# Handing the h8 and z8 work of a windowed attention block from DVE to GpSimd, and copying conv borders by two queues

**Profile.** One profiled execution on the slowest core, in us unless ns is written; L12 is line 12 of the kernel. 1 busy time (PEld: TensorE's weight loads), 2 busy tenths in 40 slices (PEclk: granted clock), 3 DMA queues, 4 the chain that ended last, 5 costly groups with the idle time before them and its releaser, 6 DMA issues. The chain is left out here.

```text
span 1214.4 us, 34644 instructions; the slowest of 8 cores (1203.9 to 1214.4 us)
## 1 busy us (share of the span) xinstructions
PE 853.5 (70%) x13965; PEld 665.0 (55%) x13965; DVE 707.5 (58%) x2412; ACT 646.2 (53%) x1291; POOL 545.8 (45%) x505
## 2 busy tenths in 40 slices
PE   0693489898846089888755368898875627788885
PEld 0663467676634077666643266566653426566663
DVE  0470048889862037888873005889885300389887
ACT  0182048777633037878644006978764400378874
POOL 3141037777743017767752104768773210145543
PEclk9998689889865599989875678989985567799986
DMA  9434511111112721112110641111111163011111
GB/s 288 117 91 70 97 44 52 54 41 61 60 33 49 118 50 54 48 41 61 60 46 27 97 70 54 42 54 61 47 55 53 33 100 67 15 28 42 41 41 53
DMA packets 39012, 76.36 MB, mean 63 GB/s; under 512 B 7168, under 2 KB 36040, under 8 KB 36672
## 3 DMA queue, kind: packets, MB, share of 16 engines
q1 hardware_dynamic: 36673, 59.65, 20.5%
q10 hardware_dynamic: 1152, 9.44, 2.4%
q0 software_dynamic: 1024, 5.01, 2.0%
HBM read 41.55 MB, written 12.58 MB: 45 GB/s over the span
## 5 line engine op out<-in xcount | busy, mean ns | idle before, releaser
L618 ACT ACTIVATE area<-ps 128x384 f32<-128x384 f32 (+4 forms) x449 | 227.4, 548 | 157.3 <-PE ps L589 63.0
L963 POOL TENSOR_TENSOR small<-small,power 128x4 f32<-128x4 f32 x157 | 189.1, 1204 | 196.9 <-DVE small L779 196.3
L618 ACT ACTIVATE kept<-ps 64x256 f32<-64x256 f32 (+3 forms) x384 | 187.8, 489 | 73.2 <-PE ps L573 30.6
L618 ACT ACTIVATE v_own<-ps 128x384 f32<-128x384 f32 (+5 forms) x152 | 81.2, 548 | 235.0 <-PE ps L469 217.8
L869 DVE COPY v_own<-ps 128x476 f32<-128x476 f32 (+2 forms) x29 | 18.8, 649 | 262.6 <-PE ps L469 262.6
L469 PE MATMUL ps<-area,conv_halo 64*64 64x68 f32 (+1 forms) x1536 | 62.3, 235 | 121.4 <-POOLq L996 121.4
L534 PE MATMUL ps<-area,w_s 96*128 96x512 f16 x192 | 82.5, 462 | 59.9 <-DVE area L901 57.2
L469 PEld LDWEIGHTS ps<-area,conv_halo 64*64 64x64 f32 x1536 | 55.7, 142 | 125.2 <-POOLq L996 122.0
L362 PE MATMUL ps<-ident_s,area 128*96 128x128 f32 x357 | 77.9, 358 | 61.5 <-DVE area L785 42.9
L1010 POOL TENSOR_TENSOR area<-area 128x768 f32<-128x768 f32 x64 | 94.9, 1483 | 51.4 <-DVE area L908 51.4
L370 PE MATMUL ps<-wv_s,win 97*64 97x96 f32 x1428 | 98.5, 292 | 25.7 <-ACT win L618 25.6
(11 more groups left out here) (73 smaller groups left out, 1730.4 us busy)
## 6 DMA issues: line engine op xcount, KB each, us to landing
kept<-in_xr SPq DMA_DIRECT2D x93, 192.0 KB, 2.4
area<-v_own SPq DMA_DIRECT2D x96, 151.9 KB, 6.3
area<-in_xw SPq DMA_DIRECT2D x64, 192.0 KB, 2.4
out<-area SPq DMA_DIRECT2D x64, 192.0 KB, 1.9
conv_own<-in_own ACTq DMA_DIRECT2D x4, 1536.0 KB, 17.1
area<-v_own POOLq DMA_DIRECT2D x32, 152.7 KB, 4.1
conv_halo<-in_halo ACTq DMA_DIRECT2D x4, 768.0 KB, 29.5
area<-in_pick SPq DMA_DIRECT2D x1, 480.0 KB
```

Source lines behind the costliest of these rows:

```text
L618: return nc.scalar.activation(o, i, ACT.Copy, scale=scale)
L963: return gp.tensor_tensor(small[:, k, 2, :], small[:, k, 1, :], power[:], ALU.pow)
```

**Old kernel.**

| | us |
|---|---|
| time, median of 3 runs | 1219.96 (1218.73 to 1225.78) |
| time of the profiled execution | 1216.18 |
| its span, slowest core | 1214.4 |
| span of the cores | 1203.9 to 1214.4 |
| busy PE, DVE, ACT, POOL | 853.5, 707.5, 646.2, 545.8 |

**Reference program.**

```python
x = x + conv_block(ln_c(x))      # x: (4, 96, 256, 256) f32
t = tokens(x)                    # (4, 65536, 96)
t = t + ffn(ln_t(t))
# conv_block:
V, QK = Wv @ x + bv, Wqk @ x + bqk
# 8x8 windows of the image rolled by 4, 3 heads of 32, per window:
p = softmax(q * scale @ k.T + bias + mask); out = p @ v
conv = depthwise_5x5(reflect_pad(V)) + bdw
return Wp @ (conv + out) + bp
# ffn, operands rounded to fp8 (5 exponent, 2 mantissa bits), sums to f16:
h = relu(q_acc(q_acc(q8(x) @ q8(W1).T) + q8(b1)));  y = q_acc(q_acc(q8(h) @ q8(W2).T) + q8(b2))
```

**Change tried.**

1. **Borders.** The 24 border copies go by two queues, those of the left half of a block from SyncE and those of the right half from ScalarE, which waits for all values and for the stores of the band before. The 8 corner copies become 16: first those of channels 0 to 23, signalled by themselves, then the rest.
2. **Conv results.** All are stored from PSUM by DVE; before, ScalarE stored every other group.
3. **LayerNorm of t.** Centring and scaling to fp8 (h8) go from DVE to GpSimd. The statistics of t and of x are taken in one pass with one rstd of up to 8 columns in place of two of 4, after the row maximum.
4. **LayerNorm of x.** Normalising beside the steps goes from GpSimd (units below 17, two tensor_tensor) and from DVE and ScalarE (the others) to DVE alone, by four tensor_scalar, one step later than before; turning and values follow one step later, and a band has one step more where a next band exists.
5. **z8.** The fp8 cast of the FFN's inner values goes from DVE to GpSimd.

```diff
-            return STEPS if nxt is None else max(STEPS, units_of(nxt) + 2)
+            return STEPS if nxt is None else max(STEPS, units_of(nxt) + 3)
@@ SyncE: copy_borders(sp, 0); ScalarE at the head of a band: copy_borders(act, 1)
+        def copy_borders(eng, w):
+            for k in range(2):
+                eng.wait_ge(s_st[k], 16 * UN // 2)
+            for c0 in range(0, C, CHUNK):
+                a, n = SLOTS * c0 + NB, SLOTS * CHUNK - NB
+                for to, of, shift in halo_copies(w):
+                    eng.dma_start(view(area, a, 16, (1, n), at=to), view(v_own, PAD + a + shift, 16, (1, n), at=of)
+                                  ).then_inc(s_halo[c0 // CHUNK], 16)
@@ TensorE
-                    if g == 0:
-                        pe.wait_ge(s_corners, 1)
+                    if g == 0 or c0 <= CHUNK <= c0 + n:
+                        pe.wait_ge(s_corners, 2 if g else 1)
...
-                    if in_range(n - 1, nxt):
-                        u = n - 1
...
+                    if in_range(n - 2, nxt):
+                        pe.wait_ge(s_xn, n - 1)
                         free(6)
-                        turn(u, 6, nxt)
+                        turn(n - 2, 6, nxt)
@@ DVE, conv stage
-                    if g % 2:
-                        dve.wait_ge(s_cv[1], g // 2 + 1)
+                    dve.wait_ge(s_cv, g + 1)
@@ DVE, step
-                    if c1 is not None:
-                        dve.wait_ge(s_t, c1 + 1)
-                        statistics(t_ring[c1 % T_RING], 3 + c1 % 2, s_tlink, 2 * c1, EPS_TOK, s_tst)
...
+                    sources = []
+                    if c1 is not None:
+                        dve.wait_ge(s_t, c1 + 1)
...
+                        sources.append((0, t_ring[c1 % T_RING], 4))
+                    if in_range(n, nxt):
...
+                        sources.append((4, xin[n % XIN_RING], unit_of(n, nxt)[2]))
+                    if sources:
+                        measure(n % 3, sources, s_link, 2 * measured(n, nxt) - 2, s_stat)
...
-                        v.tensor_tensor(tc, t_ring[c1 % T_RING], meanvar[:, 3 + c1 % 2, :, 0:1].broadcast_to([128, 4, C]),
-                                        ALU.subtract).then_inc(s_tc, 1)
...
-                        v.tensor_tensor(h8[c1 % 2], tc, small[:, 3 + c1 % 2, 2, :].unsqueeze(2).broadcast_to([128, 4, C]),
-                                        ALU.mult, saturate=False).then_inc(s_h8, 1)
...
+                    if in_range(n - 1, nxt):
+                        u = n - 1
+                        dve.wait_ge(s_rl, measured(u, nxt))
...
+                        for t in range(unit_of(u, nxt)[2]):
+                            last = normalise(u, t)
+                        last.then_inc(s_xn, 1)
...
-                        v.tensor_copy(z8[c3 % 2], y, saturate=False).then_inc(s_z8, 1)
@@ GpSimd, corners
-                for to, of, shift in corner_copies():
-                    gp.dma_start(view(area, NB, 4, (1, C * SLOTS - NB), at=to),
-                                 view(v_own, PAD + NB + shift, 4, (1, C * SLOTS - NB), at=of)).then_inc(s_corners_dma, 16)
+                for k, (c0, c1) in enumerate(((0, CHUNK), (CHUNK, C))):
+                    a, n = SLOTS * c0 + NB, SLOTS * (c1 - c0) - NB
+                    for to, of, shift in corner_copies():
+                        gp.dma_start(view(area, a, 4, (1, n), at=to), view(v_own, PAD + a + shift, 4, (1, n), at=of)
+                                     ).then_inc(s_corners_dma[k], 16)
...
-                pool.wait_ge(s_corners_dma, 16 * 8 * (band + 1))
-                pool.sem_inc(s_corners, 1)
+                for k in range(2):
+                    pool.wait_ge(s_corners_dma[k], 16 * 8 * (band + 1))
+                    pool.sem_inc(s_corners, 1)
@@ GpSimd, step: after the subtraction of the row maximum
+                    if c1 is not None or unit:
+                        rstd(n % 3, 4 if c1 is None else 0, 4 + unit, measured(n, nxt))
                     if back is not None:
                         pool.wait_ge(s_oe, back + 1)
                         gp.tensor_tensor(o_s, o_s, conv_tile(back), ALU.add).then_inc(s_oa, 1)
-                    if in_range(n, nxt):
-                        unit_rstd(n)
-                        if n < BY_POOL:
...
-                            gp.tensor_tensor(x_hat, xin[n % XIN_RING][:, 0:t, :],
...
+                    if c1 is not None:
...
+                        gp.tensor_tensor(tc, t_ring[c1 % T_RING], meanvar[:, n % 3, 0:4, 0:1].broadcast_to([128, 4, C]),
+                                         ALU.subtract).then_inc(s_tc, 1)
...
+                        gp.tensor_tensor(h8[c1 % 2], tc, small[:, n % 3, 2, 0:4].unsqueeze(2).broadcast_to([128, 4, C]),
+                                         ALU.mult, saturate=False).then_inc(s_h8, 1)
+                    if c3 is not None:
+                        pool.wait_ge(s_z16, c3 + 1)
+                        if c3 >= 2:
+                            pool.wait_ge(s_f2, c3 - 1)
+                        gp.tensor_copy(z8[c3 % 2], y16[c3 % 2], saturate=False).then_inc(s_z8, 1)
```

More of the change, by code:

```diff
@@ L43 @@
 LAG = 2
-BY_POOL = 17
 STEPS = UN + LAG + 4
@@ L77, in build @@
         table = sb("table", [128, 4, HEADS, 64])
[L78 to L81, removed]
+        stats = sb("stats", [128, 3, 8, 6])
+        meanvar = sb("meanvar", [128, 3, 8, 2])
+        small = sb("small", [128, 3, 3, 8])
+        power, eps = sb("power", [128, 8]), sb("eps", [128, 8])
         def view(t, offset, parts, *dims, at=0):
@@ L157, in build @@
         s_go = {e: sem(f"s_go_{e}") for e in ("pe", "act", "dve", "pool")}
-        s_corners_dma = sem("s_corners_copied")
+        s_corners_dma = [sem(f"s_corners_copied{k}") for k in range(2)]
         s_zt_row = sem("s_zt_row")
@@ L180, in build @@
         s_xres = [sem(f"s_xres{k}") for k in range(2)]
-        s_pr, s_t, s_tst, s_tr, s_h8, s_hp, s_ht = (sem(f"s_{n}") for n in (
-            "projected", "t", "t_statistics", "t_rstd", "h8", "h_turned", "h_stored"))
-        s_tlink, s_tc = sem("s_t_statistics_link"), sem("s_t_centred")
+        s_pr, s_t, s_h8, s_hp, s_ht = (sem(f"s_{n}") for n in (
+            "projected", "t", "h8", "h_turned", "h_stored"))
+        s_tc = sem("s_t_centred")
         s_f1, s_y = sem("s_ffn1"), sem("s_y16")
@@ L259, in channel_groups, with halo_copies @@
             return [(c, min(per, C - c)) for c in range(0, C, per)]
[L263 to L269, removed]
+        def halo_copies(w):
+            own, other, side = 64 * w, 64 * (1 - w), 1 if w else -1
+            yield own, own + LAST_ROWS, -NB
+            yield own + 16, own + FIRST_ROWS, NB
+            yield own + 32, other + OUTER, side
+        def copy_borders(eng, w):
[6 more added lines that the diff above has]
+                                  ).then_inc(s_halo[c0 // CHUNK], 16)
         def corner_copies():
@@ L295, in load_x @@
                 if u >= XIN_RING:
[L296 to L302, removed]
+                    sp.wait_ge(s_xn, u + 1 - XIN_RING)
+                    if not beside:
+                        sp.wait_ge(s_xna, u + 1 - XIN_RING)
                 sp.dma_start(flat(xin[u % XIN_RING]), xr[band * UNITS + u]).then_inc(s_xin[u % XIN_RING], 16)
@@ L320, in body @@
             def body(band, wrap, nxt):
-                for k in range(2):
-                    sp.wait_ge(s_st[k], 16 * UN // 2)
                 sp.wait_ge(s_ve, units_of(wrap))
[L324 to L328, removed]
+                copy_borders(sp, 0)
                 sp.wait_ge(s_arrived, 4)
@@ L337, in body @@
                 for n in range(last_step(nxt)):
-                    if n >= 1 and in_range(n + XIN_RING - 1, nxt):
-                        load_x(band + 1, n + XIN_RING - 1, True)
+                    if n >= 2 and in_range(n + XIN_RING - 2, nxt):
+                        load_x(band + 1, n + XIN_RING - 2, True)
                     load, store = chunks(n + 1)[0], chunks(n)[4]
@@ L471, in from_halo @@
                                       stop=(k == n - 1))
-                    last.then_inc(s_cv[g % 2], 1)
+                    last.then_inc(s_cv, 1)
                 pe.wait_ge(s_mats, 16 * 8)
@@ L481, in body @@
                 pe.wait_ge(s_qk0_e, 1)
-                for e in range(2):
-                    pe.wait_ge(s_ce[e], (len(groups) + 1 - e) // 2)
+                pe.wait_ge(s_ce, len(groups))
                 scores()
@@ L577, in body @@
                         reader[va_bank(n + 1)] = s_vae, n + 2
-                    if in_range(n - 1, nxt):
+                    if in_range(n - 2, nxt):
                         free(5)
-                        values(n - 1, 5, nxt)
-                        reader[5] = s_ve, n
+                        values(n - 2, 5, nxt)
+                        reader[5] = s_ve, n - 1
                     if c4 is not None:
@@ L640, in normal @@
```

(75 more changed lines are left out.)

67 lines of the change are left out of this document (28 added, 39 removed).

**Effect.** The kernel now needs 8.9% less time.

| | before | changed |
|---|---|---|
| median time, us | 1219.53 (1218.73 to 1225.78) | 1112.32 (1110.08 to 1116.45) |
| ratio to before, 95% interval | | 0.9115 (0.9073 to 0.9156) |
| span of the profiled execution | 1214.4 | 1111.9 |

A forecast was written before the change was run, and what follows sets the result against it. The prediction took copies to bound TensorE in the conv stage and GpSimd to become the steps' bottleneck in place of DVE. Its terms summed as 1220 - 40 + 13 - 15 = 1178 us, range 1135 to 1225.

The forecast's parts named there:

- Conv stages: Conv stage of four bands: copies bind TensorE; earlier corners and a second border queue were to give -40 us.
- A split of the corners: Conv stage: the first quarter of the corners lands early, so a quarter of the groups close during copying, about 6 us a band.
- A second queue: Conv stage: the same bytes move in less time, DMA engines being 56% busy; another 4 us a band.
- Full steps: Steps: the bottleneck moves to GpSimd and nothing is gained; small waits of +0.2 us over 64 steps, +13 us.
- The pace before: Steps of the kernel before: DVE's order was said to set a pace of about 9.3 us a step.
- DVE was said to bind no longer: Steps: DVE loses h8, centring and z8 (1.29 + 0.63 + 0.96 us) and gains up to four normalising instructions.
- GpSimd was taken for the new bound: Steps: GpSimd's work with centring, h8, z8 and one rstd of 8 columns was put at 9.4 us a step.
- Tails: Band tails: chained steps of 8 us; some five in three bands gain about 2 us each, less one 5 us step: -15 us.
- turning one step later: Band tails: the delay lets statistics, rstd, turning, values and FFN run beside each other, about 2 us a step.
- Faster by over 1%: Whole kernel: the favoured side, chance 0.77, against 0.12 for within 1% and 0.11 for slower.
- The strongest way to a slower kernel: GpSimd's rstd, h8, z8 run slowly, step 10.5 us or more; copies give only 20: about 1262 us; slower had chance 0.11.

**Why the prediction was too small, and wrong in each of its three terms.**

The change made the kernel faster, as forecast, by 107 us instead of 42 (1219.5 to 1112.3). The cause lies in the step stages, in two halves. In the steps with attention DVE and its exchange of waits with TensorE set the pace at 10.9 us a step, and the work handed to GpSimd brought that to 9.46, z8 above all (44 of 54 us, given last): with centring, h8 and z8 put back on DVE the changed kernel took 1166 us and its steps 10.85 us, so 54 us are the hand-over's, and with only z8 put back it took 1156 us. In the tails of the bands a chain between DVE and ScalarE went away: the kernel before, with nothing changed but that GpSimd normalised the last units too, took 1180 us, 37 less than without.

**Conv stages, forecast -40 us, measured +9.** The forecast had two terms. A split of the corners was to let a quarter of the groups close early, 6 us a band; that came true, as the time from the last corner copy to the steps fell from 26.6 to 20.6 us (means of eight cores, first three bands). A second queue was to move the same bytes sooner, another 4 us a band, since the DMA engines were 56% busy. This step failed. The 56% is of a stretch that begins 15 us ahead of the first copy; while they copied, the engines were 73% busy. With two queues the last border copy landed after 45.4 us instead of 46.8, and the corner copies, which TensorE waits for, after 45.4 instead of 37.8. The changed kernel with unsplit corners had them after 45.1 us and took 1138 us, so their number is not the reason. With one queue and split corners they came after 34.2 us, the conv stages summed to 238.5 us (268.8 before, 277.9 changed), and the kernel took 1079 us. So the split brings most of what was forecast for the stage (-30), and the second queue takes 39 away. Storing all results by DVE is part of both numbers; it gained nothing where the corners were unsplit (26.4 us from the corners to the steps, 26.6 before). The Trainium skill, in "DMA: Bandwidth & Descriptors", section "Queues, rings and completion order", says that each DMA engine goes round the queues that have work, packet by packet. By that rule, as an estimate, a third queue leaves the corner queue a third of the turns where it had half; the traces agree in direction, and no run here counted turns. The error was to add throughput without asking which of the sharing queues the stage waits for.

**Full steps, forecast +13 us, measured -48.** Three sub-steps failed. The pace before was put at about 9.3 us without a row behind it; the subtractions of the row maximum are 10.9 us apart in the three bands with x units and 9.15 in the last. DVE was said to bind no longer; in the three bands it did, busy 74.6 of 75.7 us. The forecast took 2.88 us a step off it and put the normalising that it gained at no price: that took 2.25 us, and the bias-and-ReLU of the FFN another 0.9 us more than before, because both ran slower beside GpSimd's new work (626 ns an instruction, 318 with centring, h8 and z8 back on DVE; 644 and 341). And GpSimd was taken for the new bound, at 9.4 us a step. Its work is 8.5: the rstd of 8 columns took 1.69 us (2.0 estimated), z8 1.51 (1.7), the addition of the conv part 1.22 where it had been 1.45. That the forecast's 9.4 us for the step after lies next to the measured 9.46 is luck: it is the sum of the wrong engine.

**Tails, forecast -15 us, measured -59.** The forecast saw a chain of 8 us a step but cut it at the wrong link. It held that turning one step later would let the links run side by side; with that alone the kernel took 1226 us and the tails stayed (253.1 us against 251.5). The link was the last units' normalising, halved between DVE and ScalarE: ScalarE ended its step waiting for a shift that DVE made behind its own wait for ScalarE. With GpSimd normalising those units the tails fell by 38 us. Merged statistics, normalising on DVE and the delay together, without the hand-over, brought 46, and the hand-over the last 13. How the 8 us between 38 and 46 are divided was not tried.

**The side and the chances.** Faster by over 1% had been given 0.77, and it came, by other ways than those forecast. The strongest way to a slower kernel, a GpSimd whose fp8 outputs run as slowly as DVE's, did not come: h8 takes 0.86 us there and took 1.29 on DVE. Its price was also not worked out from its own condition: at h8's time per column on DVE, z8 alone would take 5.2 us (1.293 / 384 x 1536), and a step of GpSimd over 13 us, not 10.5.

**What to carry to other kernels.**

Before handing work between engines, take the distance between two equal instructions in a steady stretch as the step, and sum each engine's instructions in it; a pace put down without that was 15% out here (9.3 for 10.9 us). Give the work that an engine gains a price too, and a higher one if its neighbour gets busier: centring and h8, taken off DVE, came back almost whole as slower normalising and ReLU. When several queues feed one stage, look at which queue's last transfer releases it, and take the DMA share in the copying alone: a further queue for the others made that transfer 11 us later here (34.2 to 45.4), and splitting it was worth 6 us a band. In a chain between in-order engines, look for an engine that ends its step waiting for something the other does early in its next one; giving that work to one engine cut the ring here, with GpSimd as that engine (tails -38 us) and, with other changes, with DVE (-46).

**What the runs showed of the hardware.**

- DVE and GpSimd slow one another. h8 with two SBUF inputs took 1392 ns on DVE in full steps and 561 where no GpSimd instruction ran beside it (8 of 64, in the tails). Normalising took 318 ns with centring, h8 and z8 on DVE, 541 with only z8 there and 626 in the changed kernel; bias-and-ReLU took 341, 705 and 644, and 1060 in the last band with only z8 on DVE. In the changed kernel the 51 normalising instructions with GpSimd idle beside them took 322 ns. GpSimd's addition of the conv part took 1449 ns on average before and 1218 changed. The Trainium skill, in the "GPSIMD Engine Reference", section "Key points", says that the two share their SBUF interfaces and contend where DVE's instruction has two SBUF inputs or runs in a two-port mode. h8, with two SBUF inputs, agrees; in which mode the other two ran no run here shows.
- The same h8, 128 x 384 with fp8 output, is faster on GpSimd (862 ns) than beside it on DVE (1392).
- GpSimd's power function took 1039 ns for 4 columns and 1693 for 8 in the changed kernel (1204 for 4 before). One of 8 saves 0.4 us against two of 4 at the first price, 0.7 at the second.
- In eight full steps of the changed kernel's second band the granted clock was 1.00 of full speed, 2.4 GHz, with TensorE busy 95% of the stretch; before, it was 0.92 with 84%.
- A second queue for the same border copies did not raise the rate: 110 GB/s over the first 40 us of copying in the second band, and 121 with one queue. It moved the last landing on GpSimd's queue from 34.2 to 45.4 us.
